# Stores of the feed-forward rows issued by ScalarE, a third attention-output buffer and a reordered VectorE stage in a fused attention and feed-forward layer

### What does this kernel compute?

```python
xn = layernorm(x)                       # x: 8 x 4096 x 1024, one sequence per core
q, k, v = silu(xn @ Wq), l2_norm(silu(xn @ Wk)), xn @ Wv          # 16 heads of 64
gk = log_sigmoid(xn @ Wf1 @ Wf2);  a = -k * sigmoid(xn @ Wgamma) * exp(gk)
# per token: S = S*exp(gk);  S = S + k (a.S + v);  o = q.S
o = layernorm(o * sigmoid(xn @ Wog1 @ Wog2)) * norm_w @ Wo
h = silu(xn @ w1.T * s1) * (xn @ w2.T * s2)                       # 4096 wide
h = gelu(h @ h1.T * sh1);  h = gelu(h @ h2.T * sh2)               # 4096 x 4096 each
y = x + o + h @ w3.T * s3
```

### What does the change do?

- In stages 2 and 3 the store of an `hst` row is issued by ScalarE, right behind its second gelu, and no longer by SyncE. Stage 1's stores stay with SyncE.
- In stage 1 VectorE masks the second half of the previous tile's attention products (`dve_ape(.., 1)`) right behind `mn`; the normalisation of the next x tile moves behind `kn`; x is loaded one tile further ahead.
- Tiles 24 to 31 carry 6 units each where they had 5, and TAIL is 16 units where it was 24.
- `HB` buffers swap their parity; the first load of `HB` begins at TAIL unit 0 where it began at unit 5 behind a list of waits.
- The records of the first two chunk pairs are loaded at row 120 of stage 2, not behind its last row; the transposed loads of the attention output (`oln`) get a third buffer, and the first two are issued late in stage 3. The buffer of x and y in stage 4 has four slots where it had three.

```diff
-        cnt = (..., (1, 1, 1, 0, 1, 1, 0))[b]
+        cnt = (..., (1, 1, 1, 0, 1, 1, 1))[b]
...
# vector_p1
                 e.tensor_scalar(mn[:], b45[:], 0.0, None, op0=ALU.min).then_inc(s_mn, 1)
-                if j < NT:
-                    dve_ln_norm(e, j)
+                if tk:
+                    dve_ape(e, tk - 1, 1)
...
                                 op=ALU.mult).then_inc(s_kn, 1)
+                if j < NT:
+                    dve_ln_norm(e, j)
                 for nu in PLACE[tk, 4]:
                     dve_unit(e, nu)
-                if tk:
-                    dve_ape(e, tk - 1, 1)
...
+        def act_hstore(e, Gd):
+            k, blk, oc, O = 1 + Gd // 256, (Gd % 256) // 64, (Gd % 64) // 2, 128 + Gd // 2
+            e.wait_ge(s_hg, Gd + 1)
+            e.dma_start(out=hds[k][oc, :, blk * BT:blk * BT + BT], in_=hst[O % 2][:]).then_inc(s_hs[O % 2], SBK)
...
# scalar_p2 (scalar_p3 alike)
                 act_gelu(e, Gd)
+                if Gd % 2:
+                    act_hstore(e, Gd)
...
# sync_p1, TAIL
+                if k == 0:
+                    e.wait_ge(s_v, NT)
+                if 0 <= k <= 7:
+                    sp_hload(e, 0, 4 * k, 4 * k + 4)
...
-                    sp_hload(e, 0, 0, 4)
-                if 6 <= k <= 12:
-                    sp_hload(e, 0, 4 * (k - 5), 4 * (k - 4))
...
# sync_p2
                 if oc < 16:
                     sp_hload(e, blk + 1, 2 * oc, 2 * oc + 2)
-                sp_hstore(e, 128 + J)
                 if g < 8 and q == 13:
                     sp_estore(e, g)
-            e.wait_ge(s_es, 8 * 8 * SBK)
-            sp_records(e, 0)
-            sp_records(e, 1)
+                if J == 120:
+                    e.wait_ge(s_es, 8 * 8 * SBK)
+                    sp_records(e, 0)
+                    sp_records(e, 1)
...
# sync_p3
+                if h == 460:
+                    e.wait_ge(s_os, 2 * SBK * NT)
+                    e.wait_ge(s_S, 128)
+                    sp_oln(e, 0)
+                    sp_oln(e, 1)
...
-                if h % 4 == 3:
-                    sp_hstore(e, 256 + J)
...
# sync_p4
-                if oc == 7 and blk < 3:
-                    sp_oln(e, blk + 1, ts)
+                if blk < 3 and n % 16 == 1:
+                    sp_oln(e, 2 * blk + 2)
+                if blk < 3 and n % 16 == 15:
+                    sp_oln(e, 2 * blk + 3)
```

More of the change, by code:

```diff
@@ L107, in unit_places @@
         b = tk // 8
-        cnt = ((1, 1, 1, 1, 1, 1, 1), (1, 1, 1, 1, 1, 1, 2), (1, 1, 1, 1, 1, 1, 2), (1, 1, 1, 0, 1, 1, 0))[b]
+        cnt = ((1, 1, 1, 1, 1, 1, 1), (1, 1, 1, 1, 1, 1, 2), (1, 1, 1, 1, 1, 1, 2), (1, 1, 1, 0, 1, 1, 1))[b]
         for k in range(7):
@@ L129, in sem3, with sem4 @@
         return [sem(name + "0"), sem(name + "1"), sem(name + "2")]
+    def sem4(name):
+        return [sem(name + "%d" % i) for i in range(4)]
     def sb(name, shape, dtype, st):
@@ L214, in build_program @@
             xy2 = sb("xy2", [128, 512], F32, st)
-        xy = [hst[0][:].bitcast(F32), hst[1][:].bitcast(F32), xy2[:]]
+        oln = oln + [zog[:].rearrange("p (a b) -> p a b", a=8)]
+        xy = [hst[0][:].bitcast(F32), hst[1][:].bitcast(F32), xy2[:], f2og2[:].bitcast(F32)]
+        hds = (io["hd1"], io["hd2"], io["hd3"])
         s_const, s_pw, s_wqkv = sem("const"), sem("pw"), sem3("wqkv")
@@ L240, in build_program @@
             sem("og"), sem("th"), sem("g"), sem("gb"), sem("gv"), sem("gl"), sem("gr"), sem("on"), sem("os"))
-        s_wo, s_wn, s_ol = sem("wo"), sem("wn"), sem2("ol")
+        s_wo, s_wn, s_ol = sem("wo"), sem("wn"), sem3("ol")
         s_fF, s_fW, s_fx, s_y1, s_y, s_ys = (
-            sem("fF"), sem("fW"), sem3("fx"), sem("y1"), sem("y"), sem3("ys"))
+            sem("fF"), sem("fW"), sem4("fx"), sem("y1"), sem("y"), sem4("ys"))
         def chunk_place(h):
@@ L375, in tensor_p1 @@
                 pe_unit(e, nu)
-                if k == 2:
+                if k == 5:
                     e.wait_ge(s_ea, NT)
@@ L379, in tensor_p1 @@
                     pe_ap(e, NT - 1, 0)
-                if k == 4:
+                if k == 7:
                     e.wait_ge(s_ape, 2 * NT - 1)
@@ L398, in pe_half_group @@
                 mm = e.matmul(dn01[:, bk * 512:bk * 512 + 512], ring[slot % 3][:, dc * 128:dc * 128 + 128],
-                              HB[n % 2][:, dc * BT + ts * 512:dc * BT + ts * 512 + 512],
+                              HB[(n + 1) % 2][:, dc * BT + ts * 512:dc * BT + ts * 512 + 512],
                               start=(dc == 0), stop=(dc == 31))
@@ L496, in tensor_p4 @@
                 for ts in range(2):
+                    hh = 2 * blk + ts
                     if oc == 0:
-                        e.wait_ge(s_ol[ts], 4 * SBK * (blk + 1))
+                        e.wait_ge(s_ol[hh % 3], 4 * SBK * (hh // 3 + 1))
                     for dc in range(8):
                         mm = e.matmul(pw[:, ts * 512:ts * 512 + 512], wo[:, oc, dc * 128:dc * 128 + 128],
-                                      oln[ts][:, dc, :], start=(dc == 0), stop=(dc == 7))
+                                      oln[hh % 3][:, dc, :], start=(dc == 0), stop=(dc == 7))
                     mm.then_inc(s_fW, 1)
-            e.wait_ge(s_ys[0], 22 * SBK)
-            e.wait_ge(s_ys[1], 21 * SBK)
-            e.wait_ge(s_ys[2], 21 * SBK)
+            for s in s_ys:
+                e.wait_ge(s, 16 * SBK)
         h8 = lambda t: t[:].rearrange("p (a b) -> p a b", a=8)
@@ L729, in vector_p4 @@
                 pf, pw = (dn01, b23) if m % 2 == 0 else (b45, b67)
-                b = xy[n % 3]
+                b = xy[n % 4]
                 e.wait_ge(s_fF, n + 1)
-                e.wait_ge(s_fx[n % 3], SBK * (n // 3 + 1))
+                e.wait_ge(s_fx[n % 4], SBK * (n // 4 + 1))
                 e.scalar_tensor_tensor(b, pf[:, ts * 512:ts * 512 + 512], s3c[:, oc:oc + 1], b,
@@ L878, in scalar_p3 @@
                     act_gelu(e, 256 + h // 2)
+                if h % 4 == 3:
+                    act_hstore(e, 256 + h // 2)
                 c, pos = chunk_place(h)
@@ L926, in gpsimd_all @@
                 slot_load(e, n)
-        hds = (io["hd1"], io["hd2"], io["hd3"])
         def sp_hstore(e, O):
[L932 to L937, removed]
+            blk, oc = O // 32, O % 32
+            e.wait_ge(s_l1h, 2 * (O + 1))
+            e.dma_start(out=hds[0][oc, :, blk * BT:blk * BT + BT], in_=hst[O % 2][:]).then_inc(s_hs[O % 2], SBK)
         def sp_hload(e, n, d0, d1):
@@ L950, in sp_hload @@
             for dc in range(d0, d1):
-                e.dma_start(out=HB[n % 2][:, dc * BT:dc * BT + BT],
+                e.dma_start(out=HB[(n + 1) % 2][:, dc * BT:dc * BT + BT],
                             in_=hds[k][dc, :, blk * BT:blk * BT + BT]).then_inc(s_hl[n % 2], SBK)
@@ L1007, in sync_p1 @@
                     sp_xload(e, j + 2)
+            sp_xload(e, 8)
             sp_units(e, PRE)
@@ L1010, in sync_p1 @@
                 pb, j = tk % 2, tk + 8
-                if j < NT:
-                    sp_xload(e, j)
+                if j + 1 < NT:
+                    sp_xload(e, j + 1)
                 if tk:
@@ L1029, in sync_p1 @@
             for k, nu in enumerate(TAIL):
-                if k == 1:
+                if k == 3:
                     sp_pack(e, NT - 1)
@@ L1033, in sync_p1 @@
                 sp_units(e, (nu,))
-                if k == 5:
+                if k == 0:
+                    e.wait_ge(s_v, NT)
+                if 0 <= k <= 7:
+                    sp_hload(e, 0, 4 * k, 4 * k + 4)
+                if k == 9:
                     sp_npt(e, NT - 1)
+                if k == 15:
                     for s, v in ((s_kn, NT), (s_ab, NT), (s_pk, NT), (s_kb, NT), (s_eg, NT), (s_dt, 2 * SBK * NT),
@@ L1104, in sync_p3, with sp_oln @@
                     e.dma_start(out=io["ond"][tk * 128:tk * 128 + 64, :], in_=gt[64:128, :]).then_inc(s_os, SBK)
-        def sp_oln(e, blk, ts):
-            if blk:
-                e.wait_ge(s_fW, 16 * blk - 1 + ts)
+        def sp_oln(e, hh):
+            if hh >= 3:
+                e.wait_ge(s_fW, 16 * ((hh - 3) // 2) + 15 + (hh - 3) % 2)
             for i in range(4):
-                t0 = blk * BT + ts * 512 + i * 128
-                e.dma_start_transpose(oln[ts][:, :, i * 128:i * 128 + 128],
-                                      io["ond"][t0:t0 + 128, :]).then_inc(s_ol[ts], SBK)
+                t0 = hh * 512 + i * 128
+                e.dma_start_transpose(oln[hh % 3][:, :, i * 128:i * 128 + 128],
+                                      io["ond"][t0:t0 + 128, :]).then_inc(s_ol[hh % 3], SBK)
         def sp_fx(e, n):
@@ L1116, in sp_fx @@
             blk, oc = m // 8, m % 8
-            if n >= 3:
-                e.wait_ge(s_ys[n % 3], SBK * (n // 3))
+            if n >= 4:
+                e.wait_ge(s_ys[n % 4], SBK * (n // 4))
             t0 = blk * BT + ts * 512
-            e.dma_start(out=xy[n % 3], in_=io["xT"][oc * 128:oc * 128 + 128, t0:t0 + 512]).then_inc(s_fx[n % 3], SBK)
```

(17 more changed lines are left out.)

### What did one profiled run look like?

How to read it: one execution, slowest core, us unless ns; L and a number is a source line. 1 busy time by engine, 2 the same in 40 slices (tenths; PEclk the granted TensorE clock), 3 DMA queues, 4 the chain that set the end, 5 groups by cost and what they waited for, 6 DMA issues and landing times.

```text
span 6068.6 us, 74038 instructions; the slowest of 8 cores (6032.2 to 6068.6 us)
## 1 busy us (share of the span) xinstructions
PE 5623.1 (93%) x28745; PEld 2577.5 (42%) x29312; DVE 1994.9 (33%) x2457; ACT 1303.6 (21%) x1675; POOL 204.6 (3%) x391
## 2 busy tenths in 40 slices
PE   2999999988898989999999899999999999999899
PEld 1444444433343444444444444444444444444344
DVE  1444444444347436644751012222122221001111
ACT  0545444444110111011101022222222222100000
POOL 1000000000000000000000000000000000000000
PEclk9999999999999999999999999999999999999999
DMA  6666666656875674676476566577567666568875
GB/s 125 137 148 144 144 143 140 150 118 131 165 132 101 112 139 94 107 136 119 96 137 119 107 145 144 121 146 153 111 139 158 127 130 144 108 117 173 164 182 111
DMA packets 567466, 806.78 MB, mean 133 GB/s; under 512 B 349776, under 2 KB 349776, under 8 KB 522064
## 3 DMA queue, kind: packets, MB, share of 16 engines
q0 software_dynamic: 55728, 378.07, 38.6%
q1 hardware_dynamic: 509952, 423.75, 27.5%
q10 hardware_dynamic: 1440, 0.17, 0.0%
HBM read 949.20 MB, written 184.55 MB: 187 GB/s over the span
## 4 chain that ended last, share of the span: by engine, by line
PE 84%; SPq 6%; DMA 5%; issue 2%; ACT 1%; DVE 1%; ACTq 0%; DVEq 0%; another core or an unknown queue 0%
PE dn L398 54%; PE dn L264 7%; PE b L271 6%; PE b L279 6%; PE b L490 4%; PE dn L490 3%; SPq L1050 2%; PE b L500 2%; SPq L1056 2%; SPq L1111 1%; DMA hd<-hst 1%; DMA ed<-N 1%; DMA xb<-x 1%; SPq L951 1%; DMA oln<-ond 1%
## 5 line engine op out<-in xcount | busy, mean ns | idle before, releaser
L398 PE MATMUL dn<-HB,ring 128*128 128x512 bf16 x16008 | 3550.4, 380 | 119.0 <-ACT hst L835 89.0
L398 PEld LDWEIGHTS dn<-HB,ring 128*128 128x128 bf16 x16384 | 1590.6, 98 | 2002.0 <-issue 127.6
L835 ACT ACTIVATE hst<-dn,c_sh 128x512 bf16<-128x512 f32 x512 | 351.0, 687 | 2949.2 <-PE dn L398 2767.5
L264 PE MATMUL dn<-xn,ring 128*128 128x512 bf16 x1989 | 498.9, 392 | 120.6 <-DMA xn<-xnt 115.6
L271 PE MATMUL b<-xn,ring 128*128 128x512 bf16 x2001 | 486.1, 383 | 19.7 <-DVE hst L540 17.1
L658 DVE TENSOR_TENSOR tmp<-N,E 128x62 f32<-128x62 bf16 (+30 forms) x496 | 426.5, 860 | 53.1 <-DVE E L662 1.8
L662 DVE TENSOR_TENSOR E<-E,tmp 128x62 f32<-128x62 f32 (+30 forms) x496 | 426.2, 859 | 53.1 <-DVE tmp L658 1.8
L279 PE MATMUL b<-wqkv,xn 128*128 128x512 bf16 x1507 | 359.1, 391 | 18.3 <-ACT ea L822 16.3
L264 PEld LDWEIGHTS dn<-xn,ring 128*128 128x128 bf16 x2048 | 198.8, 101 | 372.4 <-issue 160.1
L681 DVE TENSOR_TENSOR b<-b,blkS 64x512 f32<-64x512 f32 x128 | 89.7, 700 | 723.7 <-PE b L447 721.8
L271 PEld LDWEIGHTS b<-xn,ring 128*128 128x128 bf16 x2048 | 202.2, 99 | 266.2 <-issue 30.8
(11 more groups left out here) (101 smaller groups left out, 2347.8 us busy)
## 6 DMA issues: line engine op xcount, KB each, us to landing
ring<-h1t POOLq DMA_DIRECT2D x128, 1024.0 KB, 10.3
ring<-h2t POOLq DMA_DIRECT2D x128, 1024.0 KB, 11.3
hd<-hst SPq DMA_DIRECT2D x384, 256.0 KB, 9.7
HB<-hd SPq DMA_DIRECT2D x384, 256.0 KB, 10.1
ring<-w POOLq DMA_DIRECT2D x64, 1024.0 KB, 9.4
ring<-w3t POOLq DMA_DIRECT2D x32, 1024.0 KB, 9.7
xb<-x SPq DMA_DIRECT2D x32, 512.0 KB, 10.6
fmd<-fm SPq DMA_DIRECT2D x64, 256.0 KB, 3.2
```

The source lines that it names most:

```text
L264: mm = e.matmul(dn01[:, bk * 512:bk * 512 + 512], r[:, w + dc * 128:w + dc * 128 + 128], xn[b % 2][:, dc, ts * 512:ts * 512 + 512], start= ...
L398: mm = e.matmul(dn01[:, bk * 512:bk * 512 + 512], ring[slot % 3][:, dc * 128:dc * 128 + 128], HB[n % 2][:, dc * BT + ts * 512:dc * BT + ts ...
L835: e.activation(hst[O % 2][:, ts * 512:ts * 512 + 512], dn01[:, bk * 512:bk * 512 + 512], AF.Gelu, scale=(sh1c if k == 0 else sh2c)[:, oc:o ...
```

### How long did it take before?

| | before |
|---|---|
| median of 3 runs | 6062.37 us (6060.73 to 6848.03) |
| profiled execution, its own time | 6070.14 us |
| span of the profiled core (slowest of 8) | 6068.6 us (8 cores: 6032.2 to 6068.6) |
| PE (TensorE matmul) busy | 5623.1 us, 93% |
| VectorE, ScalarE busy | 1994.9 us (33%), 1303.6 us (21%) |
| mean granted TensorE clock, profiled core | 0.976 of full speed |

### What was predicted before the run?

The prediction took TensorE to bound every stage, so the change is worth what it takes from its waits and low clock: 120 + 40 + 25 + 90 = 275 us back, about 5790 us, 8 in 10 between 5735 and 5880.

### Did it help?

The edit saved 4.8% of the run time.

The kernel after took 5763.04 and 5778.90 us; against 6060.73 and 6062.37 us of the kernel before the ratio is 0.9517, with a 95% interval from 0.9484 to 0.9551, some 293 us (0.0483 of 6061.5). The profiled execution spans 5761.5 us on its slowest core (core 2).

What follows compares the result with a forecast made beforehand.

Steps and rivals of the forecast that it cites:

- The sum: Whole kernel: 120 us from stage 2, 40 and 25 from stage 1, 90 from junctions and stage 4; 275 us back, about 5790 us.
- its two terms: Stage 1: 40 us back from the waits for masked products, and about 25 us at its end from the earlier load of HB.
- The row stores: Stage 2: stores issued by ScalarE no longer stand behind the matrix store's eight slow issues; 120 us back, clock included.
- the records' wait of 14.8 us: Junctions: this wait goes nearly whole, counted with the transposed loads' wait and clock in about 90 us.
- The mask: Stage 1: of 66.5 us in 31 waits for masked products, 40 come back; the rest reappear as waits for VectorE.
- The end of stage 1: End of stage 1, 60 us with 45.30 us busy at 0.85: the earlier load of HB gives about 25 us.
- The output's loads: Stage 4: the transposed loads' wait of 67.2 us goes nearly whole, counted with the records' wait and clock in about 90 us.
- The feared way to the other side: Every batch: bursts of row loads delay weights, ScalarE delays its stores, stage 1 gives nothing; about 5960 us; within 2%: 0.06.

### Why was the prediction right?

**The sum.** Forecast were about 275 us back and 5790 us, from 5735 to 5880; the runs gave 5763.04 and 5778.90 us, 0.9517 of the time before, some 293 us. The main causes are two moves. The stores of the 4096-wide rows leave SyncE's in-order queue: this edit alone took the kernel to 0.9809 of its time (about 116 us), and taking it out of the whole change lost 109 us. The mask of the attention products moves ahead of the gate sums on VectorE: alone it gave 0.9875 (about 76 us). The rest is the sixth unit of the first feed-forward layer in each of the last eight tiles (with TAIL, the units behind the last tile, and the buffers that go with it 0.9925, about 45 us, in an interval from 22 to 68) and the output's transposed loads (below).

That the sum came so near is in part luck, since its terms missed in both directions. On core 4, whose rows the forecast read, stage 1 gave 66 us more than its two terms, stage 2 with the records 14 less, stage 3, for which nothing was forecast, lost 10, and stage 4 gave 2 more: 44 us over. On the other seven cores stage 1 gave 53 to 65 us more, and stage 4 about 19 to 26 less. The metric gained 18 more than forecast.

**The row stores: right, and for the reason given.** Forecast were 120 us back in stage 2, and the records' wait of 14.8 us on top, because a row's store stood behind the slow issues of the matrix store (VectorE's batch of inverted matrices, written out by eight transfers). Stage 2 went from 1884.2 to 1763.8 us on core 4, 120.4 us with the records in it. With the stores alone moved to ScalarE it had the same 1763.8 us on the profiled core, and TensorE's wait for the records was gone too, though they were still loaded at their old place; with all the rest of the change and the stores on SyncE it had 1884.7 us on core 4 (1865.5 to 1884.7 on the eight cores, 1877.3 to 1893.3 before). The row store stood behind sixteen transfers and a wait, not only behind the eight issues that the forecast named: SyncE issues the batch's stores, waits for them to land, and issues the next batch's loads, 40 us from one row's store to the next, where a row comes every 14 us and there are two buffers. A faster landing of the row store itself was no part of it: over 400 us of stage 2 the median landing time was 8.8 us from SyncE and 9.4 us from ScalarE. The Trainium skill says, in "Trainium Kernel Development and Optimization", section Key Constraints, that transfers issued from SP, ACT and POOL run on the same 16 DMA engines, and that issuing from several engines "only saves the sequencer's issue time". The landing times agree with it, but what was saved here was not issue time alone: it was also the wait of a neighbour in the queue.

**The mask: the term was too small.** The forecast took 40 of the 66.5 us in which TensorE waited for the masked products and let the rest reappear as waits for VectorE. Moved alone, the mask ended all 31 waits and brought the first gelu of stage 2 forward by 79.4 us on core 4 (59.5 to 80.4 on the eight). What reappeared was 14.2 us of waits for ScalarE (16.3 to 30.5 us), not 26.5 us for VectorE. So 79.4 and 14.2 us, 93.6 in all, stand against 66.5 us of waits. Most of the 27 us beyond them is clock: from 300 to 1100 us core 4 ran at 0.97 before and at 1.00 with the mask alone moved, and a matmul kept PE busy for 0.1863 us on average where it was 0.1914, which for the 3904 matmuls of that stretch is an estimated 20 us. The forecast had counted the clock for stage 2 and left it out here. The other 7 us no row isolates. VectorE had the room: it waited 3 us a tile for ScalarE (60.2 us in 20 tiles) right where the mask now stands, and 6.0 us once the mask stood there. Moving only the normalisation of the next x tile gave nothing (0.9986), since the gate sums then waited for ScalarE's logarithm, 68.3 us in 28 tiles.

**The end of stage 1: about the right size, the wrong reason.** 25 us were forecast from the earlier load of HB. With that load, the sixth unit and the shorter TAIL alone the first gelu came 35.3 us earlier on core 4 (24.4 to 35.3 on the eight), but the stretch that the load should have eased still ran at 0.91 of the clock and 84% busy (151.63 of 180 us). The gain came earlier: the last eight tiles, with a sixth unit each, went from 213.34 us busy in 240 at 0.93 to 226.93 at 1.00. A wait opened there, too: the last tile's transposes now stand behind the earlier load in SyncE's queue, and TensorE waited 18.1 us for them where it had waited 3.6; in the kernel after it is 14.1 us. That the load causes it is read from the order in the queue; no run has the load alone. Together stage 1 gave 131.2 us on core 4, of which 79.4 with the mask alone, 35.3 with the units, TAIL and HB alone, and 10.3 more when the normalisation and the earlier x were added to the mask; 6.2 us belong to no single part.

**The output's loads: the wait went as forecast, the size was that of one core.** The transposed loads' wait, 67.2 us on core 4, was 0.4 us on the slowest core after, and stage 4 lost 77.3 us on core 4, where about 75 were forecast. But the forecast had read the core with the longest such wait: on the other seven it was 39.3 to 46.6 us, and stage 4 lost 49.5 to 56.4. No run isolates the third buffer from the earlier issue; nothing else of the change but the fourth x and y slot works in that stage.

**The feared way to the other side.** The forecast feared that SyncE, no longer paced by the stores, would send row loads in bursts that delay the weights, and that ScalarE, held by the matrix batch, would delay its own stores. SyncE does send `HB` loads in bursts, 20 in 25.47 us at one place, and the weights did not come late: their median time to landing went from 10.3 to 10.7 us in stage 2, and TensorE waits for none. ScalarE's wait for the matrix batch did rise, from 0.7 to 36.1 us between the two profiled cores; on seven cores no gelu of stage 2 came too late for it, on the eighth (core 3) TensorE lost 9.3 us.

### What carries over to other kernels?

Where one in-order queue issues both a periodic store that frees a buffer and transfers that wait for something, ask of each store what stands ahead of it, waits included; issuing it from the engine that made the data takes it out of that line. Ask the same of loads that move ahead in such a queue: behind the earlier loads of HB stood transposes for which TensorE then waited 14.1 us. Idle time of a helper engine can be worth next to nothing: 205.7 us of VectorE's waits for x vanished for about 10 us, while the 2 us a tile in which TensorE waited for VectorE decided stage 1. Many short gaps can be worth more than their sum: 66.5 us of them, taken out, were worth 79.4 us on one core though 14 came back elsewhere, since the granted clock had been at 0.97 among them and was at 1.00 without them. And a wait read from the slowest core is that core's: one of 67.2 us was 39.3 to 46.6 us on the other seven.

### What had not been expected

With the transposed loads issued early, in stage 3, a new stall appeared. The timeline of SyncE's queue in the kernel after, on core 2 (start, us):

```profile
4978.88 70.02 SPq L1128 DMA_TRANSPOSE oln<-ond  x8
```

ScalarE in the same stretch (a gelu pair, and in brackets the idle time ahead of it):

```profile
5021.84 1.27 ACT L841 ACTIVATE hst<-dn,c_sh 128x512 bf16<-128x512 f32 x2 [14.23 <-DMA hd<-hst]
...
5040.36 1.27 ACT L841 ACTIVATE hst<-dn,c_sh 128x512 bf16<-128x512 f32 x2 [17.26 <-DMA hd<-hst]
...
5059.45 1.27 ACT L841 ACTIVATE hst<-dn,c_sh 128x512 bf16<-128x512 f32 x2 [17.82 <-DMA hd<-hst]
```

and the windows there (length, then busy time of PE, PE's weight loads, VectorE, ScalarE and GpSimd, granted clock, DMA share, GB/s):

```profile
5000.00:5050.00 50.00, 45.10 (x201) 19.73 (x200) 0.00 (x0) 3.91 (x6) 1.59 (x3) 0.97 1.13 90
5050.00:5100.00 50.00, 42.00 (x186) 18.31 (x185) 0.00 (x0) 3.91 (x6) 5.83 (x11) 0.93 1.08 125
...
5150.00:5204.00 54.00, 53.52 (x248) 24.07 (x246) 0.00 (x0) 5.20 (x8) 1.59 (x3) 1.00 0.47 98
```

While the eight transposes are under way, a row store from ScalarE's own queue took up to 36.4 us to land (10.4 us is the median), and the DMA share goes to 1.13 while 90 GB/s move. TensorE waits 12.9 us on this core, 9.0 and 7.2 us on two others, and not at all on the other five. It costs the metric: core 2, the slowest after, took 1958.8 us from the first chunk to the last gelu, those five 1941.7.

The place of the transposes alone does not explain it. On four cores of the kernel after they were issued in 25 to 30 us and no row store took over 11.7 us to land; on the other four they took 45 to 70 us and the slowest store 24.6 to 37.4 us. With the stores back on SyncE and the transposes at the same place, all eight cores issued them in 23 to 30 us,

```profile
5124.54 23.57 SPq L1130 DMA_TRANSPOSE oln<-ond  x8
```

and none lost time in stage 3 (1941.9 to 1942.0 us). With the stores alone, where the transposes come after the last gelu, a store of the profiled core landed within 16.1 us and stage 3 has no such wait. So the stall goes with slow transposes beside stores from ScalarE's queue; what makes them slow on four cores stays open.
